# ScalarE's gelu units ahead of the index copies and the exponential in each half of the GAT block

### What is the reference?

```python
edge_index = jnp.stack([src, dst])                       # 100,000 edges, 6,250 nodes, width 256
xn = _layernorm(x, axis=-1)
x = x + _L0_gnn_ref(xn, L0_gnn_W, edge_index) + _L0_mix_ref(xn[None], ...)[0]
x = x + _L0_ffn_ref(_layernorm(x, axis=-1)[None], ...)[0]

# _L0_ffn_ref: a GAT over 131,072 edges scores 4 experts, the best 2 of them are mixed
a_src = (h * att_src).sum(-1)
a_dst = (h * att_dst).sum(-1)
e = jax.nn.leaky_relu(a_src[src] + a_dst[dst], negative_slope=0.2)
ee = jnp.exp(e - e_max[dst])
alpha = ee / (denom[dst] + 1e-16)
agg = jax.ops.segment_sum(h[src] * alpha[:, :, None], dst, num_segments=M).reshape(M, HEADS * NUM_EXPERTS) + b_gat
...
for ei in range(NUM_EXPERTS):
    g = jnp.where(topk_i == ei, w, 0.0).sum(-1)
    hh = jax.nn.gelu(x @ W1[ei] + b1[ei], approximate=False)
    out = out + g[..., None] * (hh @ W2[ei] + b2[ei])
```

### What was edited?

In the loop of the GAT block ScalarE runs the gelu units of each half in front of the half's copies and exponential. The other engines' programs are the same.

```diff
                 with act.Fori(0, LOOPS) as s:
                     for half in range(2 * TURNS):
-                        exp_half(act, s * TURNS + half // 2, half % 2)
                         for u in units_of(half):
                             gelu(act, s * PER_LOOP + (FIRST_UNITS + u), u % EXPERTS, 2 * P)
+                        exp_half(act, s * TURNS + half // 2, half % 2)
                 for e_ in range(EXPERTS):
                     gelu(act, PAIRS * EXPERTS + e_, e_, P)
```

### What did one profiled run look like?

One profiled execution on the slowest core, in us unless ns is written; L12 is line 12 of the kernel. 1 busy time (PEld: TensorE's weight loads), 2 busy tenths in 40 slices (PEclk: granted clock), 3 DMA queues, 4 the chain that ended last, 5 costly groups with the idle time before them and its releaser, 6 DMA issues. The chain is left out here.

```text
span 2889.1 us, 25473 instructions
## 1 busy us (share of the span) xinstructions
PE 1703.7 (59%) x6320; PEld 1271.6 (44%) x6320; DVE 1360.2 (47%) x3364; ACT 1013.8 (35%) x2393; POOL 1789.4 (62%) x1830
## 2 busy tenths in 40 slices
PE   0400178887777632168777687788888788760007
PEld 0100155554444421146544476666766677660006
DVE  8998626666997696122200113332333333322166
ACT  7600044443333311035453224433444344331006
POOL 1001637777777777777777477777777777767300
PEclk9999989998555655599976698998999898885559
DMA  4003243333334773233333213222212212214728
GB/s 104 0 7 106 81 151 101 102 102 116 97 100 119 220 235 68 83 117 101 99 106 106 76 27 41 41 40 40 40 31 35 40 40 41 40 40 11 72 80 307
DMA packets 104562, 242.96 MB, mean 84 GB/s; under 512 B 34483, under 2 KB 54045, under 8 KB 101410
## 3 DMA queue, kind: packets, MB, share of 16 engines
q0 software_dynamic: 73104, 135.55, 23.2%
q1 hardware_dynamic: 30370, 100.08, 9.8%
q10 hardware_dynamic: 1008, 6.42, 0.6%
HBM read 177.01 MB, written 61.78 MB: 83 GB/s over the span
## 5 line engine op out<-in xcount | busy, mean ns | idle before, releaser
L1414 POOL DMA_INDIRECT a_rows<-tab_gat,a_stage x780 | 743.9, 954 | 246.5 <-issue 236.4
L1208 POOL DMA_INDIRECT row_buf<-tab_gnn,tile_lists x557 | 560.2, 1006 | 211.8 <-issue 189.6
L1386 PE MATMUL sum_ps<-row_buf,Dr 128*128 128x256 f32 x1114 | 426.1, 517 | 343.7 <-DMA row_buf<-tab_gnn,tile_lists 342.9
L1600 PE MATMUL yp<-room 128*128 128x256 f32 x1568 | 412.7, 426 | 175.8 <-ACT room L1623 175.8
L1386 PEld LDWEIGHTS sum_ps<-row_buf,Dr 128*128 128x128 f32 x1114 | 250.2, 248 | 490.3 <-DMA row_buf<-tab_gnn,tile_lists 271.5
L1245 ACT ACTIVATE Dr<-cst,tile_lists 128x128 f32<-128x128 f32 x833 | 254.4, 387 | 550.6 <-PE sum_ps L1386 545.8
L1600 PEld LDWEIGHTS yp<-room 128*128 128x128 f32 x1568 | 334.9, 217 | 248.1 <-ACT room L1623 174.9
L1590 PE MATMUL hid<-XT,room 128*128 (+2 forms) x1600 | 352.6, 376 | 8.7 <-PEq L1053 8.7
L1208 POOL DMA_INDIRECT room<-tab_gnn,tile_lists x276 | 275.4, 998 | 84.1 <-issue 73.7
L1590 PEld LDWEIGHTS hid<-XT,room 128*128 128x128 f32 x1600 | 300.6, 191 | 49.0 <-issue 8.8
L1440 DVE TENSOR_TENSOR a_e<-a_rows,kept 128x20 f32<-128x20 f32 x156 | 29.7, 191 | 559.2 <-DMA a_rows<-tab_gat,a_stage 546.4
(11 more groups left out here) (312 smaller groups left out, 2198.7 us busy)
## 6 DMA issues: line engine op xcount, KB each, us to landing
y_rest<-y_sb SPq DMA_DIRECT2D x24, 1024.0 KB, 3.9
XT<-y_rest SPq DMA_DIRECT2D x34, 512.0 KB, 12.2
src_rowsa<-room SPq DMA_DIRECT2D x32, 512.0 KB
a_rows<-tab_gat,a_stage POOLq DMA_INDIRECT x780
row_buf<-tab_gnn,tile_lists POOLq DMA_INDIRECT x557, 2.8
room<-y_rest SPq DMA_DIRECT2D x14, 512.0 KB, 15.1
tab_gnn<-hb ACTq DMA_DIRECT2D x7, 896.0 KB, 3.6
X<-in_x SPq DMA_DIRECT2D x7, 784.0 KB, 19.3
```

Of the source, the lines that this page charges most:

```text
L1208: pool.indirect_dma_start(rows[t % ROWS], None, tab_gnn, row_index(idx_i, t)).then_inc(landed[t % ROWS // 2], 16)
L1386: pe.matmul(ps[w % 3], Dr[:, t % (2 * BATCH_D), :], rows[t % ROWS], start=(j == 0), stop=(j == TPW - 1)).then_inc(summed, 1)
L1414: pool.indirect_dma_start(rows[:, q, r, :], None, tab_gat, row_index(stage[:, q, :], r)).then_inc(landed[q], 16)
L1600: mm = pe.matmul(yp[e_][:, v, :], hh[:, e_, k, v * P:(v + 1) * P], w2_sb[:, e_, k, :], start=(k == 0), stop=(k == FT - 1))
```

### How long did it take before?

| | before |
|---|---|
| time, median of 3 runs | 2887.6 us (2886.68 to 2888.3) |
| the profiled execution's own time | 2891.32 us |
| span of the profile | 2889.1 us |
| busy: PE, VectorE, ScalarE, GpSimd | 59%, 47%, 35%, 62% |
| gathers of the attention (line 1414) | 780, from 1717.4 to 2706.6 us, 743.9 us busy |
| exponential of a half (line 1424), 43 of them between 1950 and 2500 us | 270 ns each |
| gelu activations (line 1623) | 400, 156.0 us busy |
| TensorE's granted clock, 2400 to 2500, 2500 to 2600, 2600 to 2700 us | 0.91, 0.83, 0.50 of full speed |

### Faster or slower?

New time over old: 0.9981, so close to no change.

The changed kernel takes 2881.11 us (median of 17 runs, 2878.0 to 2884.59). The kernel before, run beside it on the same chips, takes 2886.68 us (17 runs, 2883.28 to 2889.28). The ratio is 0.9981 with a 95% interval of 0.9973 to 0.9988, so the change saves 5.57 us, 0.19%.

What follows compares the result with a forecast made beforehand. GpSimd's gathers were taken to bound the GAT block, ten per half, one every 1.25 us. Removing the wait at the loop's end gave 2887.6 - 6.1 = 2881.5 us, range 2880.0 to 2887.5.

Steps and rivals of the forecast that it cites:

- That nothing is won inside the loop: Inside the GAT loop only the gelu's lead over copies and moves grows, with no wait of GpSimd to be saved.
- a rotation: Between two exponentials ScalarE runs the gelu units of the next half instead of those of the half just ended.
- one unit moves ahead of the first copies: At the loop's start one gelu unit goes before the first copies, into idle time of ScalarE.
- The chain behind the loop: Four units follow the last exponential, ending near 2565 us; next exponential at about 2567; GpSimd wants rows at 2574.0, not waiting.
- The term of 6.1 us: At the loop's end GpSimd's wait for freed rows, 6.38 us, falls to the usual 0.30: 6.1 us saved.
- the last units come 12.5 us earlier: At the loop's end the last two units and their products come one half, 12.5 us, earlier.
- the saving survives the slow landings: Behind 2650 us landings set the pace by the gathers' number, so 6.1 us survive; otherwise about half is lost.
- The way to slower: TensorE late for a unit holds copies past GpSimd's slack, 2 us in each of 11 rounds: 2903.5 us; slower 0.05.

### Why was the prediction right, and where it was not?

**The main cause.** The measured gain, 2886.68 to 2881.11 us, comes from one place, the end of the loop; the runs leave room for at most 2 us from elsewhere. There ScalarE ran six gelu units between two exponentials, the last four of which had to wait for TensorE. GpSimd, whose gathers set the pace of the block, waited 6.38 us in one trace of the kernel before and 4.72 us in another for the rows to be freed. In the changed kernel it goes on after its usual 0.30 us. Two kernels show it from either side: with the loop left as it was and only the last four units moved one half later, the kernel took 2881.68 us; with the new order in the loop's first ten rounds and the old one in the eleventh and last, it took 2885.94 us, beside 2886.33 us for the kernel before.

**That nothing is won inside the loop: held, within the noise.** The prediction called the change a rotation without a wait of GpSimd to save in the halves. With 60 of 66 halves in the new order and the end left as before, the ratio was 1.0002 (0.9993 to 1.0012), which leaves a gain of 2.0 us possible. The 1.9 us that the gathers had gained ahead of the loop's end in the first pair of traces did not follow the order in the eight traces of these kernels. It was also said that one unit moves ahead of the first copies at the loop's start, into idle time of ScalarE: in the changed kernel's trace no wait of GpSimd for VectorE ahead of the loop's end is longer than the usual 0.30 us, so this cost nothing.

**The chain behind the loop: held closely.** It was forecast that the last four units follow the last exponential at once, end near 2565 us, that the next exponential comes at about 2567, and GpSimd is not held. They ended at 2563.1 us and the exponential came at 2565.58 us. Counted from the loop's last exponential, which came 1.5 us earlier in this trace, the forecast was 11.5 and 13.5 us and the trace shows 11.2 and 13.6. GpSimd's next half began at 2572.36 us, 6.1 us behind the end of the multiply that frees its rows, at 2566.25. Before, where GpSimd did wait for that multiply, it began 0.9 us behind it. So there are about 5.2 us of slack now, about as much as was lost.

**The size: taken from one trace.** The term of 6.1 us was the wait of the one trace of before, 6.38 less 0.30. In that execution the 32 matmuls on the chain ran at a granted clock of 0.81; in a second one they ran at 1.00, and the term is 4.4 us. In the changed kernel's first trace the same matmuls took 8.86 us too, at 0.81, but GpSimd no longer waited behind them. The medians give 5.57 us, and 5.02 us when both kernels were run again (2886.33 to 2881.31), between the two. The forecast of 2881.5 us is 0.4 us off the measured 2881.11, but part of that is luck: its start of 2887.6 us, the median of three runs, was 0.9 us above the median of 17, and its saving 0.5 us above the measured one. It put a gain of over 0.2% at a chance of 0.53 and one within 0.2% at 0.42; the measured gain is 0.19%, with an interval of 0.12 to 0.27%, so those two outcomes remain unseparated.

**That the last units come 12.5 us earlier: right for this kernel, too simple as a rule.** It was argued as a property of the order alone. With the new order in the last two halves only, ScalarE's gelus stood ahead of the exponentials and waited for TensorE, 7.46, 4.06 and 4.79 us, and GpSimd was still held for 3.31 us (2883.45 us). With it in the last two rounds the time was 2880.02 us. The lead exists only if TensorE has been fed earlier: in the changed kernel it has two units' output products to make while VectorE waits 10.40 us for a late landing, where before it idled 11.50 us. How much of the 3.31 us is the clock is not shown: in that kernel 32 of TensorE's matmuls behind the late landing took 10.18 us at a granted clock of 0.70, 3.1 us more than 32 of the same took later.

**That the saving survives the slow landings: held.** Behind 2650 us five gathers take 8 us to land instead of 6.3, and that depends on their number and not on the clock time, as was assumed: the last landing was used 143.3 us before and 143.0 us after the change, counted from the start of the 681st of the 780 gathers, the one that had been held up at the loop's end. It was used 8.03 us earlier after the change than before; 1.9 us of that had been gained ahead of the loop's end, so about 6.1 us of it are the loop's end.

**The way to slower: did not occur.** The strongest way to slower was a late TensorE that holds the copies inside the loop past GpSimd's slack, at 2 us in each of 11 rounds, a size that no row gave. It would show as waits of GpSimd there. The changed kernel has 4.6 us of waits for VectorE in all 780 gathers: one of 3.09 us at 2687.57 us, behind the loop, where the kernel before has one of 3.13 us too, and five of the usual 0.30 us.

### What carries over to other kernels?

Look at the seams of a loop before its body: a program that is spread evenly over the halves can still put six units where the body has at most two, and the one engine that sets the pace loses there in one place what the sums on the profile's page do not point to. Ask of a wait that is to be removed how large it is in a second trace, when a few microseconds decide. An order of instructions that lets one engine run ahead pays only if the engine that feeds it has already been given the work; start it some rounds before the place that needs it (here two halves ahead were too few and twelve were enough).

### What did the runs show of the hardware?

- The same 32 matmuls took 8.84 us in one trace of a kernel and 7.17 us in another, at a granted clock of 0.81 and 1.00. In the 10 us before, both traces show a granted clock of 1.00, with TensorE 7.94 us busy where the clock then fell and 8.46 us where it stayed. The mean 0.81 of a stretch at levels of 1.2 and 2.4 GHz means that part of it ran at the lower one. Elsewhere in the trace of the kernel before, behind 11.50 us of idling, 32 of the same matmuls took 9.72 us at a granted clock of 0.73. What decided the clock in the first two is open.
- A gather of GpSimd that starts while VectorE's multiply of line 1453 is under way lasts up to 1.14 us instead of 0.94. Two rows of the kernel before:

```profile
2212.99 0.37 DVE L1453 TENSOR_TENSOR a_pr<-a_rows,a_e 128x200 f32<-128x200 f32 x1 [0.39 <-ACT a_e L1424]
2213.06 1.11 POOL L1414 DMA_INDIRECT a_rows<-tab_gat,a_stage  x1 [0.30 <-issue]
```

  This gather ends 1.18 us behind the multiply's start. In that trace 63 gathers start under the multiply: the 48 that start 49 to 213 ns into it all end 1.18 to 1.19 us behind its start, as if each were held to the same moment of it, and the other 15 last 0.95 us at most. In the first traces of the two kernels 51 gathers of before and 41 of after lasted over 0.99 us, 7.4 and 5.6 us in excess of 0.944 us each. Ahead of the 661st gather, the last point compared inside the loop, these were 50 and 39, with 7.4 and 5.4 us; that difference of 2.0 us accounts for the 1.9 us by which the two traces stood apart there. In all eight traces the time to the 661st gather less this excess lies between 823.9 and 824.3 us. The Trainium skill, SBUF — State Buffer, "Who interferes with whom", says that a tensor_tensor with both inputs in SBUF contends with GpSimd's reads; these rows agree in kind, with at most 0.2 us a gather, no longer than the 0.37 us of the multiply. The same section infers that a tensor_tensor does not hold up the descriptor generation of a DMA; these indirect gathers, which also read their indices from SBUF, do last longer under one, and the measurement decides.
- About 800 us behind the first gather one set of rows landed about 6 us late in all eight traces: VectorE waited 10.2 to 10.8 us for it instead of about 6.2, and used it 18.4 to 19.2 us behind the last set that it had waited long for, instead of 12.5. Another came as late about 575 us behind the first gather, with waits of 10.3 to 11.3 us. Why is open.
- A table load of ScalarE took 1.28 us, and the next activation started 0.01 us behind its end (load from 2577.03 us, activation at 2578.32 us in the trace of the kernel before). The Trainium skill, ScalarE: Activation LUTs, "What ACT_TABLE_LOAD costs", gives 1283 ns for the load, which agrees, and 1380 ns of drain beside it, which does not show here: from the last gelu's end at 2576.78 to the load's start at 2577.03 are 0.25 us.
